# A four-layer network on one NeuronCore: the state-space layer in closed form over pairs of tiles, the Fourier layer on rings of four banks

**Profile.** One profiled execution on the slowest core, in us unless ns is written; L12 is line 12 of the kernel. 1 busy time (PEld: TensorE's weight loads), 2 busy tenths in 40 slices (PEclk: granted clock), 3 DMA queues, 4 the chain that ended last, 5 costly groups with the idle time before them and its releaser, 6 DMA issues. The chain is left out here.

```text
span 19009.7 us, 305966 instructions
## 1 busy us (share of the span) xinstructions
PE 15321.3 (81%) x109890; PEld 11063.0 (58%) x109890; DVE 16268.6 (86%) x20757; ACT 14205.6 (75%) x28037; POOL 12301.6 (65%) x8425
## 2 busy tenths in 40 slices
PE   8999999894222287888888888888888888888886
PEld 5666666571000036667666766666666676666663
DVE  6777774537777798999999999999999999999999
ACT  5666664323222258999999999999999999999994
POOL 1111110003444308999999999999999999999986
PEclk9999997877555699999999999999999999999998
DMA  1000000101111133333333333333333333343336
GB/s 58 15 13 15 13 16 32 59 21 49 35 35 35 41 147 137 124 122 116 123 120 133 134 127 133 135 126 126 122 117 124 118 125 133 126 135 134 126 115 213
DMA packets 829779, 1819.06 MB, mean 96 GB/s; under 512 B 205968, under 2 KB 436848, under 8 KB 822512
## 3 DMA queue, kind: packets, MB, share of 16 engines
q1 hardware_dynamic: 828272, 1799.49, 28.3%
HBM read 1522.41 MB, written 276.82 MB: 95 GB/s over the span
## 5 line engine op out<-in xcount | busy, mean ns | idle before, releaser
L1705 DVE TENSOR_TENSOR_SCAN sc_h<-ps,sc_dBu 128x512 f32<-128x512 f32 x8192 | 9442.3, 1203 | 419.3 <-ACT ps L1572 397.5
L1676 POOL TENSOR_TENSOR sc_dBu<-sc_du,sc_Bb 128x2048 f32<-128x2048 f32 x2048 | 9311.5, 4547 | 8.1 <-DMA sc_Bb<-BD 6.4
L1572 ACT ACTIVATE ps<-sc_de,sc_A 128x512 f32<-128x512 f32 x8192 | 5917.7, 771 | 205.4 <-DVE sc_h L1705 194.6
L1539 PE MATMUL ps<-base,sc_h 128*128 128x128 f32 x32768 | 4636.2, 281 | 1494.5 <-DVE sc_h L1705 647.0
L1637 ACT ACTIVATE sc_hs<-ps,sc_CT 128x256 f32<-128x256 f32 x12288 | 5160.5, 550 | 163.0 <-PE ps L1539 123.3
L1539 PEld LDWEIGHTS ps<-base,sc_h 128*128 128x128 f32 x32768 | 3588.1, 142 | 2573.3 <-DVE sc_h L1705 2241.8
L1551 PE MATMUL ps<-base,sc_hs 128*128 128x128 f32 x32768 | 4344.4, 276 | 0.8 <-ACT sc_Yd L1644 0.4
L1551 PEld LDWEIGHTS ps<-base,sc_hs 128*128 128x128 f32 x32768 | 3704.8, 142 | 602.3 <-issue 496.4
L449 DVE CUSTOM_DVE_ANT_0 l_T<-ps,l_rel 128x512 f32<-128x512 f32 x2048 | 1328.7, 686 | 840.8 <-PE ps L357 840.8
L302 POOL TENSOR_SCALAR l_nm<-l_mx 128x1 f32<-128x1 f32 x1024 | 270.7, 279 | 2531.6 <-DVE l_mx L449 2531.6
L416 ACT ACTIVATE l_P<-l_T,l_nm 128x1024 f32<-128x1024 f32 x1024 | 1177.0, 1149 | 319.6 <-POOL l_nm L302 319.6
(11 more groups left out here) (239 smaller groups left out, 18255.5 us busy)
## 6 DMA issues: line engine op xcount, KB each, us to landing
sc_Bb<-BD SPq DMA_DIRECT2D x2048, 512.0 KB, 6.2
sc_u<-U SPq DMA_DIRECT2D x256, 512.0 KB, 4.6
Y<-sc_Yt SPq DMA_DIRECT2D x256, 512.0 KB, 3.3
U<-cv_u SPq DMA_DIRECT2D x32, 2048.0 KB, 12.7
sc_Yt<-Y SPq DMA_DIRECT2D x128, 512.0 KB, 8.7
gt_y<-Y SPq DMA_DIRECT2D x128, 512.0 KB, 5.3
l_raw<-in_x SPq DMA_DIRECT2D x72, 288.0 KB, 4.3
st_x<-in_x SPq DMA_DIRECT2D x8, 2048.0 KB, 15.5
```

The source lines that it names most:

```text
L1539: t = nc.tensor.transpose(hT[g][:, j, h * 128:(h + 1) * 128], h_[:, h, k * 128:(k + 1) * 128], d["ident"])
L1572: nc.scalar.activation(dA[q % 3], de[n % 2][:, h, s0 * SL:(s0 + 1) * SL], ACT.Exp, scale=par[pno(n) % 2][3][:, h, m:m + 1]).then_inc(ex_do ...
L1676: nc.gpsimd.tensor_tensor(dBu[x % 3], du[n % 2][:, :, s0 * SL:(s0 + 1) * SL].unsqueeze(1).broadcast_to([128, 2, 2, SL]), Bb[x % NBB].unsqu ...
L1705: nc.vector.tensor_tensor_scan(hr[P % 3][:, x % 2, h, ::step], dA[(2 * x + h) % 3][:, ::step], dBu[P % 3][:, x % 2, h, ::step], 0.0, ALU.m ...
```

**Old kernel.**

- median of 3 runs: 18965.46 us (18960.36 to 18978.39)
- the profiled execution's own time: 19011.53 us
- its span: 19009.7 us
- PE busy: 15321.3 us (81%)
- DVE busy: 16268.6 us (86%)
- ACT busy: 14205.6 us (75%)
- POOL busy: 12301.6 us (65%)
- mean granted clock of TensorE: 0.922 of full speed

**Task.**

```
h1 = relu(h @ ff_w0 + ff_b0)            # 128 -> 512
h2 = h1 @ ff_w1 + ff_b1                 # 512 -> 128
return layer_norm(h2, ln_g, ln_b)
```

```
inp_r = delta[..., :c] * input_gate[..., :c] * Bx_r
...
def step(h_state, _):
    h_r, h_i = h_state
    Ah_r = Ar * h_r - Ai * h_i
    Ah_i = Ar * h_i + Ai * h_r
    return ((fg_r * Ah_r + inp_r, fg_i * Ah_i + inp_i), None)
```

**Modification.** In `layer1` the buffers of forward and inverse become rings of four (`XT`, `gT`, the banks `tb` and `gb`), and PE is two groups (`LAG`) ahead with its transposes. The dense stage's weights get buffers of their own and its work buffers lie in `W`, `F` and `Gm`, so that the next image is loaded and normalised (steps "xn") meanwhile. The mean over channels is taken out of the weights `w1` once, so f3's matmul goes, and f4's becomes f3. Division, scaling and residual become two DVE operations, and POOL has nothing left. In `layer2` a tile becomes a pair: 1024 points of both images, (the first 512 on partitions 0 to 63, the next on 64 to 127, the images side by side in the free dimension), 16 pairs in all. Operations are 1024 or 2048 wide. The sum of powers comes from alpha and beta with one reciprocal of 1 - tau + del; the squares it needs go to ACT. `l2_orders` writes the order of every engine by hand, and puts the next pair's A, gates and normalised input among the work of the current pair.

```diff
+        if s >= 16 and s % 4 == 0 and s < 32:
+            order.append(("xn", s // 4 - 4))
...
+    LAG = 2
...
+        XT = ph.bufs(4, "xt", 4, 128)
+        gT = [t[0:32] for t in XT]
...
+        tb, gb, hb, vb = [[bank[i] for i in r] for r in ((0, 1, 4, 5), (6, 7, 2, 3), (0, 1, 2, 7), (5, 6))]
...
+                e.dma_start(w0, I["ff0"]).then_inc(c_ld, 16)
+                e.dma_start(w1.rearrange("p a b -> p (a b)"), I["ff1"]).then_inc(c_ld, 16)
+
+                def load_x(b):
+                    sp.wait_ge(xt_mm, 64 * b)
                     for q in range(4):
                         e.dma_start(xf[:, q * 4096:(q + 1) * 4096],
                                     xin[:, b, q * 4096:(q + 1) * 4096]).then_inc(x_ld[q], 16)
...
+                    if b + 1 < B:
+                        load_x(b + 1)
...
-            @block.gpsimd
...
-                    nc.gpsimd.tensor_tensor(outr[N % 3], yr[N % 2], xr[N % 4], ALU.add).then_inc(add, 1)
...
+                    if g >= 4:
+                        pe.wait_ge(i_ev, G - 3)
...
-                            if g:
...
-                        forward(idx, 31)
+                        for g in range(32 + LAG):
+                            if g < 32:
...
+                                else:
+                                    pe.wait_ge(x_cp, G - 3)
...
+                            if g >= LAG:
+                                forward(idx, g - LAG)
...
+                            if g >= LAG:
+                                inverse(idx, g - LAG)
...
-                                nc.tensor.matmul(bank[(4 * n + m) % 3], w0[:, m * 128:(m + 1) * 128],
+                                        pe.wait_ge(h1a, 3 * (N - 1) + m + 1)
+                                nc.tensor.matmul(hb[m], w0[:, m * 128:(m + 1) * 128],
...
-                        elif f in ("f3", "f4"):
-                            if f == "f3":
-                                pe.wait_ge(h2_ev, N + 1)
-                            else:
-                                pe.wait_ge(sq_done, N + 1)
-                            pe.wait_ge(mp_fr, mp(f, N) - 3)
-                            nc.tensor.matmul(bank[5 + mp_no[f, n] % 3], d["avg"], (h2r if f == "f3" else sqr)[N % 2],
-                                             start=True, stop=True).then_inc(mp_mm, 1)
+                        elif f == "f3":
+                            pe.wait_ge(h2_ev, 2 * N + 2)
+                            pe.wait_ge(sd_done, N - 1)
+                            nc.tensor.matmul(vb[n % 2], d["avg"], sqr[N % 2], start=True, stop=True).then_inc(v_mm, 1)
...
-                            nc.scalar.activation(h2r[N % 2], bank[3 + n % 2], ACT.Identity,
-                                                 bias=sm[:, 4:5]).then_inc(h2_ev, 1)
...
+                            nc.scalar.activation(ddr[N % 4], bank[3 + n % 2], ACT.Identity,
+                                                 bias=sm[:, 8:9]).then_inc(h2_ev, 1)
...
+                            nc.scalar.activation(sqr[N % 2], bank[3 + n % 2], ACT.Square,
+                                                 bias=sm[:, 8:9]).then_inc(h2_ev, 1)
...
+                        elif f == "xn" and b + 1 < B:
+                            normalise(b + 1, n)
...
-                            v.wait_ge(mp_mm, mp(f, N))
-                            v.wait_ge(y_dv, 3 * (N - 2) + 2)
-                            nc.vector.tensor_scalar(sdr[N % 2], bank[5 + mp_no[f, n] % 3], EPS, None,
-                                                    ALU.add).then_inc(mp_fr, 1)
...
+                            nc.vector.reciprocal(s, s).then_inc(st, 1)
+                            v.wait_ge(st, 2 * N + 1)
+                            v.wait_ge(h2_ev, 2 * N + 1)
+                            nc.vector.scalar_tensor_tensor(out=y, in0=ddr[N % 4], scalar=sm[:, 5:6], in1=s, op0=ALU.mult,
...
+                            nc.vector.scalar_tensor_tensor(out=outr[N % 3], in0=y, scalar=sm[:, 6:7], in1=xr[N % 4],
+                                                           op0=ALU.add, op1=ALU.add).then_inc(y_dv, 1)
...
+def l2_orders(NP):
+
+
+    v, a, p, g = [], [], [], []
+    trans = "den ra sc Ar Ai".split()
+    v += [(k, 0) for k in ["m2"] + trans]
+    for n in range(NP):
+        nxt = n + 1 < NP
+        v += [(k, n) for k in "p q fs tau A2 fp del t2 bxr bxi u4 t4".split()]
+        v += [("m2", n + 1)] * nxt
+        v += [(k, n) for k in "inp u8 t8 PT RQ".split()]
+        v += [(k, n + 1) for k in ("den", "ra")] * nxt
+        v += [("st%d" % k, n - 1) for k in range(4)] * (n > 0)
+        v += [(k, n) for k in "u16 D rD t16 a b be y al bef Mf".split()]
+        v += [(k, n + 1) for k in ("sc", "Ar", "Ai")] * nxt
+        v += [(k, n) for k in ("ali", "sum")]
+    v += [("st%d" % k, NP - 1) for k in range(4)]
+    gates = ["%s%d" % (k, i) for k in "fgs" for i in range(4)]
+    xn = ["x%d" % i for i in range(4)]
+    a += [(k, 0) for k in ["q", "mag", "sg"] + gates + xn + ["Aq"]]
+    for n in range(NP):
+        nxt = n + 1 < NP
+        a += [("q", n + 1)] * nxt
+        a += [(k, n) for k in "tau2 dd d4 t2q d8 t4q".split()]
+        a += [(k, n + 1) for k in ["mag", "sg"] + gates[0:4]] * nxt
+        a += [("t8q", n)]
+        a += [(k, n + 1) for k in gates[4:] + xn + ["Aq"]] * nxt
+    for n in range(NP):
+        p += [(k, n) for k in ["bA", "bB"] + gates]
+    g += [("w", 0)]
+    for n in range(NP):
+        g += [("ro", n - 1)] * (n > 0)
+        g += [(k, n) for k in ("Mr", "Mi")]
+        g += [("w", n + 1)] * (n + 1 < NP)
+    g += [("ro", NP - 1)]
+    return v, a, p, g
```

The names of the orders stand for these DVE operations (`tt` is a tensor_tensor, `stt` a scalar_tensor_tensor, `M`, `S`, `T` multiply, subtract, add):

```diff
-                        nc.vector.bn_stats(d["stats"][:, h, n * 6:n * 6 + 6], outs[i][:, h, :]).then_inc(dve_s, 1)
...
+                    elif name == "ra":
+                        mine()
+                        nc.vector.reciprocal(den, den).then_inc(dve_s, 1)
+                    elif name == "sc":
+                        stt(den, sg, 0.95, den, M, M)
...
+                        v.wait_ge(act_s, A_(n, "x3"))
+                        v.wait_ge(pe_s, P_(n, "bB"))
+                        tt(p.rearrange("p a (b c) -> p (a b) c", b=2), flat4(xn), M, four(bank[2]))
...
+                        tt(p[:, 0, :], p[:, 0, :], S, q[:, 1, :])
+                    elif name == "bxi":
+                        tt(p[:, 1, :], p[:, 1, :], T, q[:, 0, :])
...
+                    elif name == "t2":
+                        v.wait_ge(act_s, A_(n, "tau2"))
+                        stt(t2, de, -2.0, sq, M, T)
...
+                    elif name == "PT":
+                        tt(q.rearrange("p a (b c) -> p (a b) c", b=2), p.rearrange("p a (b c) -> p (a b) c", b=2), M,
+                           four(A[:, 0, :]))
...
+                    elif name == "D":
+                        stt(r, de, 1.0, tau, T, S)
+                    elif name == "rD":
+                        mine()
+                        nc.vector.reciprocal(r, r).then_inc(dve_s, 1)
+                    elif name == "t16":
+                        v.wait_ge(act_s, A_(n, "t8q"))
+                        stt(fp, d8, -2.0, sq, M, T)
...
+                        v.wait_ge(pool_s, G_(n, "Mi"))
+                        stt(rq, f[i], 0.5, two(be), M, M)
+                    elif name == "Mf":
+                        tt(flat(q), flat(q), M, flat(rq))
```

More of the change, by code:

```diff
@@ L495, in l1_steps @@
 def l1_steps():
-    order, mp_no = [], {}
+    order = []
     for s in range(37):
@@ L578, in _ @@
                 pe = Eng(e)
+                pe.wait_ge(c_ld, 80)
+                nc.tensor.matmul(bank[7][:, 0:1], d["avg"], sm[:, 4:5], start=True, stop=True).then_inc(cb_mm, 1)
                 def forward(idx, g):
                     G = 32 * idx + g
-                    pe.wait_ge(c_ld, 48)
                     pe.wait_ge(x_cp, G + 1)
@@ L821, in layer2 @@
+        t4, t8 = fs, t2
+        flat = lambda t: t.rearrange("p a b -> p (a b)")
+        flat4 = lambda t: t.rearrange("p a b c -> p (a b) c")
+        by2 = lambda t: t.rearrange("p (b c) -> p b c", b=2)
+        two = lambda t: t.unsqueeze(1).broadcast_to([128, 2, t.shape[1]])
+        four = lambda t: t.unsqueeze(1).broadcast_to([128, 4, N])
         bank = [ps[:, i, :] for i in range(8)]
-        c_ld, k_cp, pk_mm, pk_cp, act_s, pe_s, dve_s, pool_s, mv_a, mv_mm = ph.sems(10)
-        bas_ld, xc_ld, xp_ld, res_ld, out_st = (ph.sems(2) for _ in range(5))
+        c_ld, w_ok, b_mm, b_ok, eps_ok, dve_s, act_s, pe_s, pool_s, mv_a, mv_mm, dm_ok, hm_ok = ph.sems(13)
@@ new lines, in _ @@
+                load_xc(0)
+                load_res(0)
+                load_xc(1)
+                for n in range(NP + 1):
+                    if n:
+                        sp_.wait_ge(pool_s, G_(n - 1, "ro"))
+                        for o, x in packed(out.rearrange("p a (b c) -> p a b c", b=2), xout, n - 1):
+                            e.dma_start(x, o).then_inc(out_st, 16)
+                    if n + 1 < NP:
+                        load_res(n + 1)
```

(24 more changed lines are left out.)

690 lines of the change are left out of this document (353 added, 337 removed).

**Estimate beforehand.** DVE, with holes, was taken to bound the third layer, and PE the second layer's fully busy forward stage at clock 0.50. Terms of -1077 and -155 made -1232 off the 18965.46 median: 17,733, say 17,730 us; 80% range 17,560 to 17,900.

**After the run.** Run time went down by 6.7%.

The changed kernel takes 17705.72 us (median of 4 runs, 17702.42 to 17714.48) against 18971.92 before: 0.9334 of the time, 95% interval 0.9318 to 0.935. 17,730 was forecast, with a range of 17,560 to 17,900. The profiled execution spans 17712.7 us, 1297.0 less than the one before. Of that the second layer gives 222.9 (1343.4 to 1120.5, between the ends of the layers' last matmuls) and the third 1085.3 (2154.0 to 1068.7); unchanged code takes the other 11 back.

What follows compares the result with a forecast made beforehand.

Steps and rivals of the forecast that it cites:

- Third layer: Third layer: 16 pairs of 65.2 us on DVE plus start and end, 1077 against 2154 us, so -1077.
- lock at `den`: Third layer, DVE: `den` waits behind POOL's `Mr`, one lock in a pair, 2.2 us; -35 over 16 pairs without it.
- POOL blocks everything: Rival, third layer: `ro`, `Mi` and `w` on POOL stop DVE too, 11.7 us a pair, +187, 17,920; chance 10%.
- Softplus: Third layer, ACT: price without any row; slower than before (2%) only if each of four costs 29 us or more.
- not ready: Rival, third layer: the next pair's preparation comes late and shows, about 20 us a pair, +320, 18,050; chance 7%.
- Second layer: Second layer: dense, its ends, turnaround, rings and start sum to -155 us.
- Dense with its ends: Second layer: one mean matmul less in each of 64 blocks, -55; shorter wait for ACT at the last matmul, -10.
- Turnaround: Second layer, dense stage's end to image two's first forward matmul: 44.0 us become about 4, -40.
- Tail: Second layer, DVE's end behind PE's in the dense stage: 18.3 us become about 7, second image only, -11.
- Inverse, my open term: Second layer, slow inverse stage: waits of 20.5 us go, twice, -41, clock still low; -38 more if it holds.
- Forward: Second layer, forward stages: no hole, so four banks instead of two are worth nothing unless the clock changes.
- more clock: Rival, second layer: three of four forward stages could run at full clock, 33 us each; 17,695 to 17,596; chance 22%.

Runs made afterwards that it cites:

- e3: The changed kernel with `den` one place further ahead on DVE, between PT and RQ, when POOL is idle; 17668.06 us, 0.9299.
- e8: The changed kernel with the next pair's m2, den, ra, sc, Ar, Ai behind `sum` on DVE, its roots, gates and input behind `t8q` on ACT; 17855.82 us.
- e9: The third layer of the changed kernel with the second layer of the kernel before; 17907.5 us, 0.9431.
- e4: The changed kernel with the dense stage's square root three steps behind instead of four and the division four instead of five; 17675.29 us, 0.9306.
- e2: The kernel before, with `W` for the second axis loaded only after the inverse stage along the first axis; 18975.97 us, 1.0002.
- e1: The changed kernel with the second layer's rings two deep and PE one group ahead, as before the change; 17786.64 us, 0.9358.
- e12: The changed kernel with PE one group ahead, as before the change, but the rings four deep; 17780.54 us, 0.9355.
- e7: The changed kernel with the first four transposes of a second forward stage waiting only for their own banks, not the whole inverse stage; 17676.07 us, 0.9312.
- e6: The changed kernel with 24 unused 128x512 matmuls in each of two PE waits, at image one's and image two's first forward stage; 17642.58 us, 0.9292.
- e5: The changed kernel once more, unaltered, beside three other runs on their chip; 17710.27 us, 0.9326.

**Why the prediction came out right.**

*Third layer* (-1077 forecast, -1085 measured). The extrapolated prices held: 2292 ns for 2.291, 6553 for 6.55, `den` at 2.61 us for about 2.6, and a pair of 64.80 for 65.2. The lock at `den` was where it was put, and the neighbours that were said to be free of POOL were: `p` beside `ro` took 2287 ns. That settles the rival in which POOL blocks everything. With the rule of the Trainium skill (SBUF — State Buffer, Who interferes with whom), a port pair that is locked as a whole, the trace agrees: `den` took 427 ns without POOL (e3) and 2.61 us behind it. Softplus cost nothing that shows: four activations took 2.42 us. The rival "not ready" would have been worth 10.3 a pair, not the 20 that I put: the 20 were ACT's chain in full, and in e8 DVE's own 6 us of preparation run beside a part of it.

*Second layer* (-155 forecast, -223 in the profile, about -200 by e9). The sum fell 45 to 68 us short, and its terms missed both ways. That the whole time came within 24 us is in part luck: -1232 was 65 short of the 1297 between the two profiles, but it was taken off a median that lay 46 below the execution from which the terms were read.
- Dense with its ends: -65 forecast, 287.5 + 287.5 to 250.6 + 251.9, -72.5.
- Turnaround: -40 forecast, -36 measured, but the step "three groups of transposes and one ACT copy remain" overlooked DVE. The bank that the fifth group's matmuls need is emptied by an engine with three divisions in hand. The wait moved, and the clock fell in it.
- Tail: -11 forecast, -0.6 measured (PE's wait at the layer's end, 20.29 us before and 19.71 after). The step "about 7 remain" counted one block's work where DVE has three to four blocks' left, at 5.55 us each; e4, one step less, takes 4.9 us off both this wait and the turnaround's.
- Inverse, my open term: -41 forecast with the clock down, -81 measured with it up. The step failed twice. "The waits go, 32 x 0.64 = 20.5 us" took the loader's idle time for holes of PE, which the earlier trace rows had at 91.49 of 92.5 us; at the same clock the edit is worth 52.1 - 51.5 = 0.6 us. And the reason for a clock that stays down, the transfer, fell with e2. PE's lead is what holds it: one group ahead, image one's first inverse stage fell in all five kernels profiled (before, e1, e2, e9, e12) and image two's in two; two groups ahead, none of 36 inverse stages in nine kernels ran below 0.99. That a wait of 0.23 us decides it is shown by e12 only as the one difference in the records. With the same wait, the mix stage ahead tells which stage falls: one group ahead, the seven that fell stood behind a mix stage at a mean clock of 0.88 to 0.90, in which the clock had risen 12.8 to 13.1 us before the inverse stage began; the thirteen that held, all ten along the second axis among them, stood behind 0.82 to 0.87, with 11.6 to 12.5 us. Two groups ahead, all twelve stages behind a mix stage at 0.88 to 0.91 held. This is read from the profiles afterwards; no run moved the rise on purpose.
- Forward: 0 forecast, -31.5 in this profile by the stage at 47.8 us. This is the rival *more clock*, in part. My argument against it, 72 of 72 us busy at 0.50, was beside the point: a forward stage that follows a full-clock inverse stage is a different case from one that begins low. But it doesn't simply keep the level at which it is entered. With PE two groups ahead and no matmuls added to them, 15 of 16 second forward stages dipped to 0.50 at their begin; in ten of them the clock was back some 3 us later on the stage's own work, in five it stayed down. The Trainium skill (TensorE: Matmul & The Clock Gate, What's actually happening) has activity release the throttle; the ten stages agree with that, the five and the first forward stage, busy for 73.00 of 73 us at 0.50, don't.

What tips a second forward stage behind a full-clock inverse stage stays open as a cause. With PE two groups ahead it held in 11 of 16 (ten after a dip), and neither the wait (e7) nor the transfer explains it. Two things in the profiles narrow it. PE's lead counts here too: one group ahead, all three such stages (image two's in e1, e2 and e12) stayed at 0.50, though the clock fell there at the moments at which it came back two groups ahead, 0.5 us before to 0.2 us after the first transpose. And the moment goes with the outcome: in the ten that came back the clock fell between 0.6 us before and 0.5 us after the stage's first transpose, in the five that stayed down 1.7 us before or 0.6 to 0.9 us after. In the changed kernel these are image one's second forward stage (first transpose at 3279.41, clock back later) and image two's (3800.87, stayed down):

```profile
3279.00:3280.00 1.00, 0.59 (x3) 0.59 (x4) 0.36 (x1) 0.00 (x0) 0.00 (x0) 0.65 0.00 0
...
3801.00:3802.00 1.00, 1.00 (x6) 1.00 (x7) 0.00 (x0) 0.17 (x1) 0.00 (x0) 0.77 0.00 0
```

A mean of 0.65 in the first microsecond puts the fall at 3279.3, one of 0.77 in the second at 3801.5. That is fifteen stages sorted afterwards, not a test.

**What to carry to other kernels.**

Price wide operations by the slope of two widths in the trace, and place each operation against POOL by what its inputs are; that gave a 1085 us change within 8. When a wait is removed, walk on until the next engine with a backlog: a part of what PE gained at the turn it lost again four groups later. And where identical programs run a stage at two levels of TensorE's clock, read it from several profiles, stage by stage, and try a few heavy matmuls in waits that PE has anyway.

**What the runs showed of the hardware.**

The same instruction stream, PE busy throughout, runs a whole stage at either level: a second forward stage took 46.7 to 48.0 us (without added matmuls) or 78.8 to 79.3. The granted clock moved at the begin of such a stage or not at all in it: it fell within 2 us of the first transpose, and either came back some 3 us later or was at 0.50 to the end. The forward stage's own work brought it back in ten of fifteen such dips, and didn't raise it in the first forward stage's 73 us of unbroken work. In e6 the added matmuls began at 3121.10 and the granted clock was 1.00 from 3124 on, through the wait in which it otherwise stood at 0.50 or fell to it, and through the forward stage behind. Between identical programs (first profile and e5) one stage differed by 31 us for that alone, a fifth of a per cent of this kernel's time.
